# A new table of planned begins, and a new division of the copies of transposed probabilities between ScalarE and VectorE

## What was changed

Two tables get new contents; no instruction is added, removed or resized, and no buffer, bank or semaphore changes. `MOVED_BY_ACT` has 94 ones in place of 74 (70 of its 128 entries differ), so 94 copies of transposed units are ScalarE's and 34 VectorE's. `TIMES` is new in nearly all entries, from a plan in which a mask step ends when its accumulator is read. In the old table the smallest distance from a `mask` to its `exp` is 0.20 us (unit 4: 4470 and 4490), in the new one the distance of that unit is 0.78 us.

```diff
-MOVED_BY_ACT = tuple(c == "1" for c in "10010011011111101000001111000110000101100110101000110110011001101110100001111111111101000101101111110110110011011110011010100111")
+MOVED_BY_ACT = tuple(c == "1" for c in "11100101111110111111110110101001111011010101110101101111100101100111011101100111111111111111010101111011110101111100111111011111")
...
-        "job": (509, 555, 898, 948, 1196, 1289, 1380, 1471, 1562, 1653, 2006, 2059, 2105, 2222, 2325, 2415, 2461,
+        "job": (409, 455, 933, 983, 1232, 1325, 1416, 1507, 1597, 1688, 1779, 1894, 1940, 2033, 2124, 2286, 2471,
...
-        "mask": (3919, 4036, 4086, 4136, 4470, 4535, 4600, 4797, 4988, 5360, 5425, 5506, 5648, 5769, 5834, 6374, 6777,
+        "mask": (3955, 4080, 4130, 4180, 4441, 4507, 4572, 4638, 4861, 4927, 5063, 5128, 5390, 5529, 5600, 5744, 5988,
...
-        "exp": (4056, 4126, 4195, 4326, 4490, 4569, 4713, 4827, 5198, 5380, 5458, 5539, 5669, 5795, 5922, 6394, 6797,
+        "exp": (4019, 4142, 4210, 4342, 4519, 4633, 4778, 4856, 4939, 5063, 5509, 5636, 5717, 5797, 5878, 5959, 6132,
...
-        "load_stack": (11562, 12849, 15077, 18273),
+        "load_stack": (11419, 12706, 14873, 16812),
...
-        "out": (15212, 15307, 15415, 15621, 15717, 15808, 16024, 16138, 16264, 16540, 16655, 16770, 25503, 25599,
-        25690, 25918, 26009, 26100, 26371, 26462, 26553, 26828, 26919, 27010),
-        "hidden": (18320, 18610, 18719, 18788, 19069, 19140, 19208, 19276, 19584, 19654, 19781, 19867, 20545, 20627,
+        "out": (15120, 15215, 15306, 15514, 15629, 15743, 16003, 16147, 16320, 16551, 16677, 16780, 24070, 24167,
+        24258, 24487, 24578, 24669, 24940, 25031, 25122, 25396, 25486, 25577),
+        "hidden": (18215, 18407, 18594, 18662, 18925, 19019, 19117, 19185, 19495, 19565, 19645, 19713, 20297, 20385,
...
-        39213, 39556, 39626, 39694, 39762, 39830, 39901, 39969, 40041),
+        38502, 38845, 38915, 38983, 39051, 39120, 39190, 39258, 39331),
```

More of the change, by code:

```diff
@@ new lines @@
+        "job": (409, 455, 933, 983, 1232, 1325, 1416, 1507, 1597, 1688, 1779, 1894, 1940, 2033, 2124, 2286, 2471,
[5 rows of a table added]
+        "round": (487, 554, 1015, 1072, 1642, 1811, 1875, 1972, 2247, 2371, 2549, 2822, 2886, 3046, 3264, 3330, 3387,
+        3629, 3904, 4278, 4712, 5351, 8441, 9076, 9392, 9714, 9973, 10239, 10817, 11504, 14242, 14942),
+        "evac": (564, 633, 1082, 1151, 1755, 2009, 2083, 2152, 2332, 2459, 2616, 2946, 3019, 3113, 3340, 3414, 3483,
+        3703, 4007, 4352, 4788, 5455, 5917, 6609, 6943, 7395, 7916, 8515, 9170, 9487, 9807, 10064, 10306, 10924,
@@ L78 @@
+        11586, 12196, 12848, 13668, 14339, 15035),
+        "store": (1841, 2095, 2418, 3031, 4092, 4438, 4873, 5541, 11009, 11672, 14424, 15120),
+        "load_weight": (987, 1492, 2958, 3305, 10222, 10264),
+        "weight": (739, 1129, 2710, 2943, 5142, 5248, 13612, 13766),
+        "weight_lo": (853, 1243, 2824, 3056, 5268, 5361, 13737, 13942),
         "load_context": (320,),
         "load_rest": (400,),
-        "load_tokens": (5457, 5499),
-        "ln_stats": (1286, 1413, 1539, 1666, 5900, 6046, 6245, 6440),
@@ L110 @@
-        "invert": (4205, 4410, 4708, 4916, 5490, 5630, 6029, 6690, 6987, 7287, 7612, 7828, 8291, 8544, 8815, 8942,
[4 rows of a table removed]
-        "norm": (4240, 4288, 4438, 4486, 4735, 4794, 4943, 5002, 5518, 5576, 5659, 5718, 6095, 6154, 6720, 6778, 7017,
[8 rows of a table removed]
-        "turn": (4315, 4364, 4570, 4594, 4942, 5002, 5120, 5250, 5603, 5663, 5789, 5824, 6223, 6258, 6893, 6928, 7157,
[8 rows of a table removed]
-        "move": (4396, 4426, 4666, 4792, 5053, 5182, 5277, 5323, 5714, 5749, 5876, 6003, 6290, 6336, 6972, 7005, 7283,
[8 rows of a table removed]
-        "load_stack": (11562, 12849, 15077, 18273),
[3 rows of a table removed]
@@ L146 @@
-        "o_hi": (7947, 9511, 11773, 13998, 17194, 19015, 21758, 25328),
-        "o_lo": (8026, 9681, 11903, 14136, 17367, 19370, 21880, 25395),
-        "load_res": (14082, 23625),
-        "raw": (13585, 13625, 13665, 13705, 15431, 15619, 15749, 19166, 19365, 19668, 20617, 20746, 21421, 21550,
[4 rows of a table removed]
-        "split": (14966, 15095, 15226, 18952, 19152, 19454, 20402, 20465, 21197, 21298, 22348, 22492, 23141, 23252,
[4 rows of a table removed]
-        "split_lo": (15290, 15478, 15607, 19025, 19223, 19527, 20475, 20605, 21279, 21409, 22421, 22565, 23214, 23343,
[4 rows of a table removed]
@@ L164 @@
-        "out": (15212, 15307, 15415, 15621, 15717, 15808, 16024, 16138, 16264, 16540, 16655, 16770, 25503, 25599,
-        25690, 25918, 26009, 26100, 26371, 26462, 26553, 26828, 26919, 27010),
-        "hidden": (18320, 18610, 18719, 18788, 19069, 19140, 19208, 19276, 19584, 19654, 19781, 19867, 20545, 20627,
[8 rows of a table removed]
-        "act_hi": (18888, 19390, 20337, 21131, 22282, 23075, 23831, 24568, 25200, 26744, 27660, 28531, 29116, 29666,
-        30244, 30794, 31344, 31893, 32443, 32992, 33542, 34092, 34641, 35191, 35740, 36290, 36840, 37389, 37939,
@@ L177 @@
-        38488, 39038, 39588),
-        "act_lo": (18982, 19503, 20434, 21247, 22389, 23172, 23914, 24720, 25275, 26854, 27796, 28607, 29268, 29789,
-        30396, 30940, 31489, 32039, 32589, 33138, 33688, 34237, 34787, 35337, 35886, 36436, 36985, 37535, 38085,
-        38634, 39184, 39733),
-        "value": (19362, 19432, 20040, 20160, 20276, 20477, 20963, 21031, 21229, 21300, 21976, 22149, 22217, 22414,
[8 rows of a table removed]
-        "add": (19572, 19713, 20143, 20359, 20503, 20644, 21078, 21171, 21381, 21501, 22097, 22313, 22457, 22591,
[8 rows of a table removed]
@@ L199 @@
-        "final": (31501, 31681, 31722, 31797, 40117, 40193, 40269, 40344),
-        "res_bias": (14769, 14901, 15030, 15160, 24229, 24358, 24536, 24665),
-        "out_evac": (15538, 15941, 16420, 16897, 25813, 26223, 26708, 27194),
[6 rows of a table removed]
-        "logits": (17954, 28156),
-        "logits_evac": (18261, 28463),
-        "logits_turn": (18515, 28569),
-        "router_exp": (18625, 28660),
-        "route": (18716, 19051, 19438, 28903, 29336, 29724),
+        "load_tokens": (5621, 5663),
+        "ln_stats": (1322, 1449, 1575, 1882, 6269, 6480, 6814, 7011),
@@ new lines @@
+        "ln_rstd": (1480, 1587, 1714, 2021, 6409, 6621, 6955, 7152),
+        "ln_apply": (1702, 1829, 2220, 2406, 6761, 7205, 7342, 7464),
+        "sel": (2215,),
+        "sel_split": (2274,),
+        "score": (3872, 4300, 4745, 5239, 5885, 6304, 7354, 7884, 8601, 9008, 9633, 10227, 10780, 11232, 11777, 12208,
[5 rows of a table added]
+        "mask": (3955, 4080, 4130, 4180, 4441, 4507, 4572, 4638, 4861, 4927, 5063, 5128, 5390, 5529, 5600, 5744, 5988,
[8 rows of a table added]
+        "exp": (4019, 4142, 4210, 4342, 4519, 4633, 4778, 4856, 4939, 5063, 5509, 5636, 5717, 5797, 5878, 5959, 6132,
[8 rows of a table added]
@@ new lines @@
+        "invert": (4230, 4426, 4745, 5047, 5194, 5727, 5888, 6144, 6397, 6678, 7259, 7583, 7796, 7985, 8382, 8596,
[4 rows of a table added]
+        "norm": (4258, 4306, 4453, 4501, 4772, 4831, 5075, 5133, 5221, 5280, 5756, 5815, 5918, 5976, 6173, 6232, 6464,
[8 rows of a table added]
+        "turn": (4351, 4400, 4515, 4630, 4914, 4949, 5145, 5204, 5292, 5473, 5927, 5982, 6108, 6143, 6269, 6355, 6597,
[8 rows of a table added]
+        "move": (4432, 4470, 4598, 4703, 4992, 5017, 5212, 5417, 5463, 5590, 6039, 6086, 6202, 6213, 6388, 6504, 6853,
[8 rows of a table added]
+        "load_stack": (11419, 12706, 14873, 16812),
[3 rows of a table added]
@@ new lines @@
+        "o_hi": (8161, 9334, 11726, 13459, 16903, 17860, 21043, 23922),
+        "o_lo": (8256, 9418, 11793, 13599, 16983, 17951, 21134, 23989),
+        "load_res": (14076, 22231),
+        "raw": (13603, 13643, 13683, 13723, 15302, 15528, 15835, 19041, 19198, 19568, 20416, 20545, 21119, 21248,
[4 rows of a table added]
+        "split": (15008, 15071, 15132, 18826, 18986, 19353, 20201, 20264, 20851, 20914, 21938, 22163, 22701, 22764,
[4 rows of a table added]
+        "split_lo": (15161, 15386, 15693, 18899, 19057, 19426, 20274, 20404, 20977, 21107, 22011, 22236, 22774, 23033,
[4 rows of a table added]
@@ new lines @@
+        "out": (15120, 15215, 15306, 15514, 15629, 15743, 16003, 16147, 16320, 16551, 16677, 16780, 24070, 24167,
+        24258, 24487, 24578, 24669, 24940, 25031, 25122, 25396, 25486, 25577),
+        "hidden": (18215, 18407, 18594, 18662, 18925, 19019, 19117, 19185, 19495, 19565, 19645, 19713, 20297, 20385,
[8 rows of a table added]
+        "act_hi": (18763, 19289, 20098, 20977, 22001, 22587, 23293, 23999, 25769, 26406, 27300, 27885, 28434, 29047,
+        29534, 30083, 30633, 31182, 31732, 32282, 32831, 33444, 33930, 34480, 35030, 35579, 36129, 36678, 37228,
@@ new lines @@
+        37778, 38327, 38877),
+        "act_lo": (18844, 19414, 20217, 21065, 22120, 22709, 23377, 24134, 25877, 26499, 27451, 28031, 28563, 29130,
```

(12 more changed lines are left out.)

## The program it belongs to

```python
def reference(x, ctx_1024, Wq, bq, Wk, bk, Wv, bv, Wo, bo, expert_sel, keys, values, route_scale):
    # B, S, D = 8, 1024, 512; 16 heads of 32; window of 128 keys either side; 16 experts of 128, top 4
    x = x + xattn(layernorm(x), ctx_1024, ctx_1024)
    return x + ffn(layernorm(x))

def xattn(Q, K, V):
    q, k, v = heads(Q @ Wq + bq), heads(K @ Wk + bk), heads(V @ Wv + bv)
    scores = jnp.einsum('bhqd,bhkd->bhqk', q, k) / jnp.sqrt(32.0)
    rel = jnp.arange(S)[None, :] - jnp.arange(S)[:, None]
    scores = jnp.where((rel >= -128) & (rel <= 128), scores, -1e9)
    out = jnp.einsum('bhqk,bhkd->bhqd', jax.nn.softmax(scores), v)
    return merge(out) @ Wo + bo

def ffn(x):
    p = sigmoid(x @ expert_sel.T)
    sel_val, sel_idx = top_k(p, 4)
    sel_val = sel_val / clip(sel_val.sum(-1), 1e-9) * route_scale
    scores_all = relu(jnp.einsum('btd,edh->bteh', x, keys))
    values_all = jnp.einsum('bteh,ehv->btev', scores_all, values)
    return (take(values_all, sel_idx) * sel_val[..., None]).sum(2)
```

## The kernel as it stood

| | before |
|---|---|
| time, median of 3 runs | 416.89 us (416.85 to 416.89) |
| profiled execution: its own time | 416.25 us |
| profiled execution: span of the slowest core | 414.4 us (cores: 412.3 to 414.4) |
| TensorE busy | 388.5 us (94%), 2,212 instructions |
| VectorE busy | 288.1 us (70%) |
| ScalarE busy | 199.3 us (48%) |
| GpSimd busy | 179.8 us (43%) |
| chain that ended last | TensorE 86%, VectorE 5%, DMA 3%, issue 2%, ScalarE 1% |

### Its profile

One profiled execution on the slowest core, in us unless ns is written; L12 is line 12 of the kernel. 1 busy time (PEld: TensorE's weight loads), 2 busy tenths in 40 slices (PEclk: granted clock), 3 DMA queues, 4 the chain that ended last, 5 costly groups with the idle time before them and its releaser, 6 DMA issues.

```text
span 414.4 us, 6998 instructions; the slowest of 8 cores (412.3 to 414.4 us)
## 1 busy us (share of the span) xinstructions
PE 388.5 (94%) x2212; PEld 297.3 (72%) x2212; DVE 288.1 (70%) x725; ACT 199.3 (48%) x485; POOL 179.8 (43%) x229
## 2 busy tenths in 40 slices
PE   2879969999799998999999999999989999999996
PEld 2668748676566676766776877788768888888884
DVE  3564677678776886796978785488596555566665
ACT  3245664468685875675676762222223233322320
POOL 1402254244444429733555659323244444444430
PEclk9999988999999998999999999999999999999999
DMA  7943360000346968205411133302232633333302
GB/s 208 264 127 115 129 219 9 2 2 0 104 119 156 214 212 203 97 2 135 115 52 51 53 84 121 102 2 76 76 103 77 201 105 101 98 85 97 103 1 101
DMA packets 38452, 42.69 MB, mean 103 GB/s; under 512 B 3328, under 2 KB 23808, under 8 KB 38416
## 3 DMA queue, kind: packets, MB, share of 16 engines
q1 hardware_dynamic: 37552, 40.68, 34.6%
q10 hardware_dynamic: 864, 1.57, 1.0%
HBM read 34.90 MB, written 6.82 MB: 101 GB/s over the span
## 4 chain that ended last, share of the span: by engine, by line
PE 86%; DVE 5%; DMA 3%; issue 2%; ACT 1%; DVEq 0%; SPq 0%; POOL 0%; ACTq 0%
PE bank L1132 21%; PE bank L1157 20%; PE bank L998 11%; PE bank L1055 9%; PE bank L1007 6%; PE bank L1094 6%; PE bank L1075 5%; PE bank L1039 3%; PE bank L1020 3%; DMA c_in<-ctx_dram 2%; PE bank L989 1%; DMA q_scratch<-q_stage 1%; PE bank L1112 1%; DVE wv_lo L794 1%; PE bank L1104 1%
## 5 line engine op out<-in xcount | busy, mean ns | idle before, releaser
L940 DVE SCALAR_TENSOR_TENSOR x<-bank,gates,x 128x512 f32<-128x512 f32 x128 | 90.8, 744 | 46.8 <-PE bank L1157 46.2
L664 POOL TENSOR_SCALAR probs<-probs,row_inv 128x384 f32<-128x384 f32 (+1 forms) x128 | 70.4, 564 | 92.2 <-DVE row_inv L858 92.0
L727 ACT ACTIVATE probs<-neg_scores,neg_max 128x384 f32<-128x384 f32 (+1 forms) x128 | 75.2, 589 | 41.2 <-DVE neg_max L849 37.0
L849 DVE CUSTOM_DVE_ANT_0 neg_scores<-bank,window 128x384 f32<-128x384 f32 (+1 forms) x128 | 63.7, 517 | 12.7 <-PE bank L1020 6.7
L682 POOL TENSOR_TENSOR values_lo<-raw_expert,values_hi 128x512 fp32r<-128x512 f32 x32 | 41.3, 1292 | 49.4 <-ACT values_hi L766 49.4
L1055 PE MATMUL bank<-ident,probs 128*128 128x128 f32 x352 | 56.6, 283 | 1.3 <-DVE probs_t L511 1.0
L682 POOL TENSOR_TENSOR keys_lo<-raw_expert,keys_hi 128x512 fp32r<-128x512 f32 x32 | 41.4, 1294 | 33.6 <-ACT keys_hi L766 33.6
L1055 PEld LDWEIGHTS bank<-ident,probs 128*128 128x128 f32 x352 | 42.1, 143 | 15.9 <-issue 8.0
L774 ACT ACTIVATE active_hi<-bank 128x512 fp32r<-128x512 f32 x32 | 19.1, 596 | 70.8 <-PE bank L1132 39.9
L1157 PE MATMUL bank<-values_hi,active_hi 128*128 128x512 f32 x128 | 51.7, 404 | 0.2 <-DVE x L940 0.2
L1132 PE MATMUL bank<-x_t_hi,keys_hi 128*128 128x512 f32 x128 | 50.6, 395 | 1.2 <-DVE active_lo L928 1.2
(11 more groups left out here) (122 smaller groups left out, 661.7 us busy)
## 6 DMA issues: line engine op xcount, KB each, us to landing
raw_expert<-L_ffn_keys_dram SPq DMA_DIRECT2D x32, 256.0 KB, 2.9
raw_expert<-L_ffn_values_dram SPq DMA_DIRECT2D x32, 256.0 KB, 2.6
stack_k<-k_scratch SPq DMA_DIRECT2D x12, 320.0 KB, 7.7
stack_q<-q_scratch SPq DMA_DIRECT2D x12, 256.0 KB, 4.4
c_in<-ctx_dram SPq DMA_DIRECT2D x4, 512.0 KB, 9.0
x_in<-x_dram SPq DMA_DIRECT2D x4, 512.0 KB, 7.3
k_scratch<-k_stage SPq DMA_DIRECT2D x4, 512.0 KB, 3.2
q_scratch<-q_stage SPq DMA_DIRECT2D x4, 512.0 KB, 6.9
```

Source lines behind the costliest of these rows:

```text
L664: pool.tensor_scalar(p, p, row_inv[:, u % RING:u % RING + 1], 1.0, ALU.mult, ALU.mult).then_inc(normed, 1)
L727: act.activation(probs[:, u % RING, lo:hi], neg_scores[:, u % NSM, lo:hi], ACT.Exp, bias=neg_max[:, u % RING:u % RING + 1], scale=-1.0, ac ...
L849: dve.tensor_tensor_reduce(out=neg_scores[:, u % NSM, lo:hi], in0=bank[score_ring(u)][:, lo:hi], in1=window[:, lo:hi], scale=-SCALE, scala ...
L940: dve.scalar_tensor_tensor(out=x2[blk][:, t, :], in0=bank[value_ring(n * TB + t)][:], scalar=gates[:, blk, t, e:e + 1], in1=x2[blk][:, t, ...
```

## Measured

The edit saved 1.5% of the run time.

The kernel after takes 410.4 us (411.40 and 409.39 us, the two timed executions in which both dies ran alike; in the others one die's clock was far lower). The kernel before took 416.9 us on the same chip. The ratio is 0.985 with an interval of 0.980 to 0.989: about 6.4 us less, from only two executions of the kernel after. The profiled execution took 411.40 us with a span of 409.3 us on its slowest core (core 4) and 404.6 to 407.2 us on the others.

A forecast was written before the change was run, and what follows sets the result against it. TensorE was taken to bound the kernel. The planned 7.1 us, less about 1.0 for the plan's origin and 1 for orders not followed, gave 5.1 us: 416.9 - 5.1 = 411.8 us, range 408.8 to 415.6 us.

The forecast's parts named there:

- TensorE bounds the kernel, and an order can only close holes ahead of about 264 us: Last experts are TensorE alone, 12 matmuls in 2.72 us; only earlier holes behind softmax, projections and router can be saved.
- None of the moved copies lies on the chain, and ScalarE's idle time has room for them: 20 copies moved: 10.5 us less on VectorE, 9.0 us more on ScalarE, most fitting its waits of 32.2 and 22.9 us.
- The slower ending that the prediction named: Transposes' banks wait on ScalarE, 16.98 of 20 us busy at 140 to 160 us: 419.9 us; chance of slower 0.12.
- The old table queued an exponential only 0.20 us behind its mask, so that ScalarE stood at it with ready work behind: In ScalarE's queue: mask and accumulator's read last 0.60 us together, so exponentials were queued too early; no separate saving given.
- 7.1 us planned: In the new plan, the last value step comes 7.1 us earlier than in the old one.
- the plan's earlier origin: The plan's first job moves from 5.09 to 4.09 us, but the first load sets it on the chip: 1.0 us off.
- orders that the chip doesn't follow: Deduction of 1 us from the remaining 6.1 us for planned orders not kept on the chip, leaving 5.1 us.

## Review

### Why the prediction was right in its number and wrong in two of its reasons

The forecast was 411.8 us, 5.1 us faster, within 408.8 to 415.6 us; measured were 410.4 us, 6.4 us faster (ratio 0.985, 0.980 to 0.989).

**Main cause.** The new order of the queues brings 4.4 of the 6.4 us: with the new table of begins and the old division of the copies the kernel took 412.7 us, against 417.4 us of the kernel before on that chip. On the median core it wins 4.0 us from the first expert of block 0 to the first expert of block 1, counted as time less the work done in it, and nothing ahead of that (0.8 and 0.4 us more up to the first output projection and from there to the first expert). The new division adds the rest, all ahead of the experts, and only within the new order: by itself in the old queues it took the kernel from 417.4 to 421.7 us. Its share is about 2 us on the slowest core, by intervals that overlap. It is about 4 us on the median core, whose span is 414.1 us before, 409.9 us with the order alone and 405.6 to 406.1 us with both.

**TensorE bounds the kernel, and an order can only close holes ahead of about 264 us.** Right in kind. TensorE's instructions are the same 2,212, the steady part is untouched (12 matmuls in 2.72 us in both kernels), and the span shrinks because TensorE stands less. The bound of 264 us was too early: one hole lay at 308 us, where VectorE did four gate products (1.68 us) ahead of the `active_lo` that TensorE waited 1.19 us for. With that one step moved behind it in the kernel before, the time fell to 415.5 us from 417.3 (ratio 0.9955, 0.9938 to 0.9972), 1.9 us with an interval from 1.2 us, so that one table entry is worth about a fifth of the gain or more.

**None of the moved copies lies on the chain, and ScalarE's idle time has room for them.** Wrong. The sum took them as neutral: 10.5 us off VectorE, 9.0 us onto ScalarE. Idle time in total isn't room at the right place. The same division costs over 4 us in the old order and wins 2 to 4 us in the new one. It is also more than 20 copies: 45 go to ScalarE and 25 come back. The slower ending that the prediction named, ScalarE as the queue on which the banks wait, is real and shows with the division alone, where TensorE's waits for ScalarE's copies rose from 0.4 to 2.4 us on core 0, a part of the 4 us. In the new order ScalarE was less busy between 140 and 160 us than in the kernel before (14.24 to 16.65 us of the 20 on the eight cores, after 16.97 to 17.61).

**The old table queued an exponential only 0.20 us behind its mask, so that ScalarE stood at it with ready work behind.** This step failed. Putting every exponential of the old table at least 0.60 us behind its mask leaves ScalarE's order of steps as it was; nothing was planned in between. What the new table has is a longer distance, 1.57 us in the median in place of 0.51, and the waits of exponentials for the mask fell from 32.2 to 8.6 us between 60 and 264 us. That distance counts in the new order: with the exponentials pulled up to 0.60 us behind their masks the kernel after took 415.9 us, and TensorE's waits for copies on ScalarE went from 1.2 to 5.1 us. But shorter waits of exponentials are not by themselves a gain: with the new division alone they also fell on core 0, from 37.7 to 30.0 us over the whole span, and the kernel got slower.

**The sum, 7.1 us planned, less 1.0 for the plan's earlier origin, less 1.0 for orders that the chip doesn't follow.** The first took off something real. The first transposes began at 9.45 us before and 9.54 us after, so that the origin gained nothing. For the second no run shows a term of that size. The last TensorE instruction of the median core begins at 408.8 and 401.8 us, 7.0 us earlier. That this meets the planned 7.1 us is luck in part: the plan's 7.1 holds an origin that the chip didn't give, and the measured 7.0 holds some gain of TensorE's clock (last section), of which the plan knows nothing. That the forecast of 5.1 us lies close to the measured 6.4 us is luck in part as well: the metric is the slowest core, and that one (409.3 us, core 4) stood 3.5 us behind core 0 (405.8 us).

**What stays open.** The parts don't add up: the new order up to the output projection of block 0 and the old one behind it took 416.9 us, the old one first and the new one behind it 416.8 us, neither with any of the 6.4 us to speak of. For the second the loss is seen: attention had to be five units further ahead at the cut, and the output projection began at 165.8 us in place of 157.6 on core 0. The 3.0 us won from the first expert of block 0 to the output projection of block 1 (9.4 us beyond the pace before, 6.4 after) were followed to their place in the trace but not undone by a run: 1.9 us of them stood ahead of the matmuls of the scores, whose banks come free with VectorE's masks. The weight loads ahead of those matmuls, 60 to 264 us, before (core 1) and after (core 4), idle time and its releasers last, show the same way:

```profile
L1020 PEld LDWEIGHTS bank<-stack_k,stack_q 96*128 96x128 f32 x64 | 11.9, 190 | 7.8 <-DVE neg_max L849 4.0 <-issue 2.5
```

```profile
L1020 PEld LDWEIGHTS bank<-stack_k,stack_q 96*128 96x128 f32 x64 | 11.8, 189 | 4.0 <-DVE neg_max L849 1.6 <-issue 1.0
```

No run has the new order on one engine and the old on the others, and none moves the 45 and the 25 copies apart, so that the gain isn't divided further among engines or copies.

### What to carry to other kernels

Where a table orders several in-order queues, the tables of order and of who does the work are one choice: moving 20 copies net to the engine with more idle time cost over 4 us in queues planned for the old division and won 2 to 4 us in queues planned for the new. Before a whole plan is made anew, look in the trace for small work standing ahead of the one step that the bottleneck waits for; here four gate products put behind one `active_lo` gave 1.9 us. And compare stages net of the work done in them: the first expert begins 1.3 us later in the faster kernel, which is ahead all the same, because it has 12 more transposes behind it. Look at the median core beside the slowest: here the one gains about 8 us and the other 6.4 us.

### What the runs showed of the hardware that was not expected

The granted clock of TensorE differs between cores that run the same program. These are stretches of the kernel after, 140 to 180 us on core 0 and then on core 4. The columns are the stretch and its length, then the busy time of TensorE, its weight loads, VectorE, ScalarE and GpSimd, TensorE's granted clock, and DMA.

```profile
140.00:160.00 20.00, 18.23 (x120) 13.60 (x113) 14.46 (x44) 16.65 (x44) 11.47 (x14) 1.00 0.67 173
160.00:180.00 20.00, 19.37 (x136) 15.07 (x135) 15.42 (x51) 14.63 (x44) 14.92 (x24) 1.00 0.64 158
```

```profile
140.00:160.00 20.00, 17.00 (x119) 12.26 (x112) 13.68 (x42) 14.24 (x36) 10.00 (x14) 1.00 0.54 148
160.00:180.00 20.00, 19.93 (x114) 15.91 (x113) 13.46 (x46) 14.18 (x42) 15.09 (x22) 0.92 0.55 143
```

Core 4 was busy for 17.00 us of the 20 before 160 us, core 0 for 18.23; behind that core 4 got a mean clock of 0.92, a part of the stretch at the lower level of 1.2 GHz, and finished 114 matmuls where core 0 finished 136, of not quite the same kinds. The Trainium skill, page "TensorE: Matmul & The Clock Gate", section "Part 1: The HAM clock gate (the "warmup" mystery)", says that the clock has these two levels and is held by activity; these two cores agree with that, but core 5, busy for 17.45 us of the 20, kept 1.00.

The clock also differs between the two kernels, most of all early. This is core 0 from 40 to 80 us, before and then after:

```profile
40.00:80.00 40.00, 36.41 (x240) 26.32 (x242) 28.22 (x83) 21.40 (x57) 15.11 (x25) 0.91 0.27 93
```

```profile
40.00:80.00 40.00, 37.15 (x266) 26.32 (x265) 28.73 (x97) 26.97 (x76) 18.37 (x29) 1.00 0.31 93
```

What it costs is an estimate, and an upper bound: the shortfall of the clock times the span, as if TensorE were never waiting for anything else. It gives 0.006 x 405.8 = 2.4 us on core 0 and 0.013 x 409.3 = 5.3 us on core 4, and their difference would be most of the 3.5 us between them. For the dies' medians it gives 5.4 and 4.1 us before (0.987 of 412.9, 0.990 of 413.4) and 2.4 and 3.7 us after (0.994 of 405.4, 0.991 of 406.4). So between 0.4 and 3 us of what the stages show may come through the clock, in a kernel that leaves TensorE standing less. That a lower clock isn't always a longer span is seen in the kernel before: its cores at 0.987 and 0.988 span 412.3 to 414.4 us, those at 0.992 span 412.6 to 414.1 us. No run here holds the clock while it changes the order.
